# Layer 2 self-attention: negated row maxima spread once per head pair and added by VectorE before an in-place exponential

**Profile.** The page is one execution under the profiler, slowest core; times in us unless marked ns, Lnnn a source line. Parts: engine busy times, 40 slices in busy tenths (PEclk is TensorE's granted clock), DMA queues, the critical chain, the costliest instruction groups (busy, mean ns, idle before and its releaser), DMA issues.

```text
span 2127.3 us, 33822 instructions
## 1 busy us (share of the span) xinstructions
PE 2015.8 (95%) x14074; PEld 763.2 (36%) x14074; DVE 1393.0 (65%) x1911; ACT 1225.8 (58%) x1535; POOL 751.7 (35%) x464
## 2 busy tenths in 40 slices
PE   7999999999899898889999999999999998888897
PEld 3433333333455322223333333333345553222232
DVE  6787877765787668875464544445445667878652
ACT  3444444444577577777664454444456666766785
POOL 2476666676866100000004444554551210000000
PEclk8999999999999899999999999999999999999999
DMA  8000000000100110000000000000000000000000
GB/s 199 2 1 1 2 1 1 1 1 1 41 1 1 33 26 1 1 1 2 1 16 1 1 1 1 1 1 1 1 1 1 1 2 1 1 1 1 1 6 15
DMA packets 30265, 19.72 MB, mean 9 GB/s; under 512 B 21089, under 2 KB 27169, under 8 KB 29729
## 3 DMA queue, kind: packets, MB, share of 16 engines
q1 hardware_dynamic: 28992, 15.92, 3.0%
q10 hardware_dynamic: 1120, 1.64, 0.2%
HBM read 16.51 MB, written 1.05 MB: 8 GB/s over the span
## 4 chain that ended last, share of the span: by engine, by line
PE 79%; DVE 9%; ACT 8%; issue 3%; POOL 1%; DMA 1%; SPq 0%; DVEq 0%; POOLq 0%; ACTq 0%
PE banks L1490 13%; PE banks L1440 11%; PE banks L1467 10%; PE banks L1375 8%; PE banks L1498 6%; PE banks L1525 5%; DVE neg_max L1897 5%; ACT probs L1710 4%; PE banks L1543 4%; PE banks L1420 3%; PE banks L1473 3%; PE banks L1550 2%; PE banks L1358 2%; PE banks L1448 2%; PE banks L1363 2%
## 5 line engine op out<-in xcount | busy, mean ns | idle before, releaser
L1897 DVE TENSOR_REDUCE neg_max<-banks 128x2 f32<-128x1024 f32 (+1 forms) x640 | 712.8, 1133 | 271.9 <-PE banks L1440 271.1
L1710 ACT ACTIVATE probs<-banks 128x1024 f32<-128x1024 f32 (+1 forms) x576 | 573.0, 1025 | 304.6 <-PE banks L1473 227.1
L2044 POOL TENSOR_TENSOR probs<-probs 128x1024 f32<-128x1024 f32 x192 | 455.4, 2404 | 305.2 <-PE banks L1490 292.1
L1440 PE MATMUL banks<-qk 64*128 64x512 bf16 (+1 forms) x2048 | 307.1, 386 | 30.0 <-DVE neg_max L1897 12.7
L1467 PE MATMUL banks<-qk 64*128 64x512 bf16 (+1 forms) x2048 | 303.5, 383 | 25.4 <-ACT probs L1710 11.1
L2048 POOL TENSOR_TENSOR heads_out<-heads_out,recip 128x512 f32<-128x512 f32 x32 | 40.5, 1266 | 675.4 <-ACT recip L1728 675.4
L1490 PE MATMUL banks<-probs,vs 128*32 128x512 f32 x2048 | 246.2, 598 | 0.0
L2022 POOL TENSOR_TENSOR rope_buf<-rope_buf 128x512 f32<-128x512 f32 (+1 forms) x104 | 128.4, 1247 | 165.9 <-DVE rope_buf L1848 165.8
L1467 PEld LDWEIGHTS banks<-qk 64*128 64x128 bf16 (+1 forms) x2048 | 88.3, 93 | 265.1 <-issue 87.6
L1440 PEld LDWEIGHTS banks<-qk 64*128 64x128 bf16 (+1 forms) x2048 | 90.3, 94 | 251.5 <-issue 85.5
L1835 DVE TENSOR_TENSOR rope_buf<-banks,wide_cross 128x1024 f32<-128x1024 f32 x96 | 114.2, 1211 | 50.2 <-PE banks L1375 47.3
(11 more groups left out here) (179 smaller groups left out, 2699.0 us busy)
## 6 DMA issues: line engine op xcount, KB each, us to landing
wide_cross<-cross_in SPq DMA_DIRECT2D x2, 1536.0 KB, 7.8
region<-kept_in SPq DMA_DIRECT2D x2, 768.0 KB, 4.1
wide_self<-self_in SPq DMA_DIRECT2D x1, 1536.0 KB, 6.5
xs<-x_in SPq DMA_DIRECT2D x4, 256.0 KB, 9.8
wide_cross<-kept_in SPq DMA_DIRECT2D x2, 512.0 KB, 6.9
wide_self<-self_in SPq DMA_DIRECT2D x16, 64.0 KB, 7.2
wide_cross<-cross_in SPq DMA_DIRECT2D x16, 64.0 KB, 7.6
out<-xs SPq DMA_DIRECT2D x4, 256.0 KB, 2.5
```

What stands on the lines that cost most here:

```text
L1440: last = nc.tensor.matmul(to, q_side(G, st.p, ql)[rows, q * P:(q + 1) * P], k_side(G, st.p, kl)[rows, 0:nk], start=n == 0, stop=n == len(t ...
L1710: last = nc.scalar.activation(probs[0:a.nk, st.slot, :, :], banks[0:a.nk, st.fill.bank:st.fill.bank + 2, :], ACT.Exp, scale=a.scale)
L1897: last = nc.vector.tensor_reduce(to, src, AXIS_X, ALU.max, negate=True)
L2044: last = nc.gpsimd.tensor_tensor(so_far, so_far, probs[:, G.probs[st.p, st.t].slot, :, :], ALU.add)
```

**Starting point.**

| | before |
|---|---|
| time, median of three | 2127.44 us |
| the profiled execution: its own time / its span | 2129.12 / 2127.3 us |
| granted TensorE clock, mean | 0.978 |
| PE (TensorE matmul) busy | 2015.8 us, 95% |
| DVE (VectorE) busy | 1393.0 us, 65% |
| ACT (ScalarE) busy | 1225.8 us, 58% |
| POOL (GpSimd) busy | 751.7 us, 35% |
| share of TensorE in the chain that ended last | 79% |

**Task.**

```python
h = _ada_ln(x, t, n1_w, n1_b)
q = (h @ q1).reshape(4, 512, 16, 64);  k, v likewise from h
sim = jnp.einsum('bihd,bjhd->bhij', q, k) * 64 ** -0.5
attn = jax.nn.softmax(sim, axis=-1)
x = jnp.einsum('bhij,bjhd->bihd', attn, v).reshape(4, 512, -1) @ o1_w + o1_b + x
```

**Change tried.** For this attention alone (`lifted`), the one-mask product is taken out of the score units. It runs once per head pair into its own two banks (`lift`), ScalarE copies it to SBUF (`raise`, into buffers that are idle in this layer), VectorE adds it to each score unit on the way from PSUM to `probs` (`less`), and the exponential runs in place in `probs`. The score banks are now freed by the VectorE add, not by the exponential. The key of the value products is moved from 1.0 to 2.5 us behind the end of their scores.

```diff
+        self.lifted = self.name == "L2s"
+VD = 2.5
+    if a.lifted:
+        for p in range(2):
+            lkey = (t0 - 5.0) + 0.5 * p
+            spare = old2.lessened[p] if old2 and old2.a.lifted else None
+            lift = pl.add("lift", "pe", lkey, 216, [G.shift], mode="row64", banks=2, G=G, p=p)
+            raised = pl.add("raise", "act", lkey + 0.01, 905, [lift, spare], G=G, p=p)
+            raised.frees, raised.lift, raised.spare = [lift], lift, spare
+            G.raised[p] = raised
-    sc, mode = (876, "row64") if a.wide else (222, "row32")
+    sc, mode = (657 if a.lifted else 876, "row64") if a.wide else (222, "row32")
...
-            ex = pl.add("exp", "act", key + 0.01, 905, [fill], G=G, p=p, t=t)
-            ex.frees = [fill]
+            if a.lifted:
+                fill.need.append(G.raised[p])
+                less = pl.add("less", "dve", key + 0.005, 1141, [fill, G.raised[p]], G=G, p=p, t=t)
+                less.frees, less.fill, less.raised = [fill], fill, G.raised[p]
+                ex = pl.add("exp", "act", key + 0.01, 930, [less], G=G, p=p, t=t)
+                ex.less, less.read_by, G.lessened[p] = less, ex, less
+            else:
+                ex = pl.add("exp", "act", key + 0.01, 905, [fill], G=G, p=p, t=t)
+                ex.frees = [fill]
...
-        key = t0 + L * (t + 1) / a.tiles + 1.0
+        key = t0 + L * (t + 1) / a.tiles + (VD if a.lifted else 1.0)
...
+        def raised(G, p):
+            return (rope_buf if G.par == 0 else hqk)[:, p, :, :]
...
-                        if a.wide:
+                        if a.wide and not a.lifted:
                             for j in range(2):
                                 rows = slice(64 * j, 64 * j + 64)
                                 last = nc.tensor.matmul(banks[0:nk, st.bank + j, :], one_mask[rows, st.p, 0:nk],
                                                         shift[rows, G.par, :], start=False, stop=True)
+                    elif kind == "lift":
...
+                        for j in range(2):
+                            rows = slice(64 * j, 64 * j + 64)
+                            last = nc.tensor.matmul(banks[:, st.bank + j, :], one_mask[rows, st.p, :],
+                                                    shift[rows, G.par, :], start=True, stop=True)
...
+                    elif kind == "raise":
...
+                        last = nc.scalar.activation(raised(G, st.p), unit(st.lift), ACT.Identity)
+                    elif kind == "exp" and a.lifted:
...
+                        lifted = probs[:, st.less.slot, :, :]
+                        last = nc.scalar.activation(lifted, lifted, ACT.Exp, scale=a.scale)
...
+                    elif kind == "less" and a.lifted:
...
+                        last = nc.vector.tensor_tensor(probs[:, st.slot, :, :], unit(st.fill), raised(G, st.p), ALU.add)
```

More of the change, by code:

```diff
@@ L91, in __init__ @@
         self.rope = self.layer == 0
-        self.turned = self.wide and self.cross
         self.keys = NC if self.cross else N
@@ L97, in __init__ @@
         self.name = f"L{self.layer}{'c' if self.cross else 's'}"
+        self.turned = self.wide and self.cross
+        self.lifted = self.name == "L2s"
         self.biased = self.name in ("L1c", "L3s")
@@ L109, in __init__ @@
         self.maxima, self.scored, self.probs, self.V, self.turned = [], [], {}, [], {}
+        self.raised, self.lessened = {}, {}
         self.parts = self.rows = None
@@ L639, in turned_unit @@
     G.turned[p, "less"], G.turned[p, "scale"] = less, scale
-    G.probs[p, 0] = keep
+    G.probs[p, 0] = less.read_by = keep
     G.scored.append(red.fill)
@@ L903, in schedule @@
                         continue
-                if kind == "less" or kind == "exp" and not st.a.turned:
+                if kind == "less" or kind == "exp" and not (st.a.turned or st.a.lifted):
                     slot = None
@@ L978, in schedule @@
                 G = st.G
+                if kind == "less":
+                    st.read_by.slot = st.slot
                 if G.a.turned:
-                    G.probs[st.p, 0].slot = st.slot
                     slots[st.slot] = ("free", [G.V[0]])
@@ L1458, in _ @@
                             pe.wait_ge(*done(pl.clear))
-                        if fresh("pe", G.shift):
+                        if not a.lifted and fresh("pe", G.shift):
                             pe.wait_ge(*done(G.shift))
+                        for x in G.low if a.lifted else ():
+                            if fresh("pe", x):
+                                pe.wait_ge(*done(x))
                         lo, nk = st.t * P, a.nk
@@ L1468, in _ @@
                                                         k_side(G, st.p, kl)[rows, lo:lo + nk],
-                                                        q_side(G, st.p, ql)[rows, :], start=n == 0, stop=not a.wide)
-                        if a.wide:
+                                                        q_side(G, st.p, ql)[rows, :], start=n == 0,
+                                                        stop=n == len(terms) - 1 and (a.lifted or not a.wide))
+                        if a.wide and not a.lifted:
                             for j in range(2):
@@ L1474, in _ @@
                                                         shift[rows, G.par, :], start=False, stop=True)
+                    elif kind == "lift":
+                        if fresh("pe", G.shift):
+                            pe.wait_ge(*done(G.shift))
+                        if fresh("pe", pl.clear):
+                            pe.wait_ge(*done(pl.clear))
+                        for j in range(2):
+                            rows = slice(64 * j, 64 * j + 64)
+                            last = nc.tensor.matmul(banks[:, st.bank + j, :], one_mask[rows, st.p, :],
+                                                    shift[rows, G.par, :], start=True, stop=True)
                     elif kind == "values":
@@ L1687, in _ @@
                         last = nc.scalar.activation(shift[:, G.par, :], bank(G.rows), ACT.Identity)
+                    elif kind == "raise":
+                        if fresh("act", st.spare):
+                            act.wait_ge(*done(st.spare))
+                        if fresh("act", st.lift):
+                            act.wait_ge(*done(st.lift))
+                        last = nc.scalar.activation(raised(G, st.p), unit(st.lift), ACT.Identity)
+                    elif kind == "exp" and a.lifted:
+                        if fresh("act", st.less):
+                            act.wait_ge(*done(st.less))
+                        lifted = probs[:, st.less.slot, :, :]
+                        last = nc.scalar.activation(lifted, lifted, ACT.Exp, scale=a.scale)
                     elif kind == "exp" and a.turned:
@@ L1897, in _ @@
                         last = nc.vector.tensor_reduce(to, src, AXIS_X, ALU.max, negate=True)
+                    elif kind == "less" and a.lifted:
+                        for x in st.slot_after:
+                            if fresh("dve", x):
+                                dve.wait_ge(*done(x))
+                        if fresh("dve", st.raised):
+                            dve.wait_ge(*done(st.raised))
+                        if fresh("dve", st.fill):
+                            dve.wait_ge(*done(st.fill))
+                        last = nc.vector.tensor_tensor(probs[:, st.slot, :, :], unit(st.fill), raised(G, st.p), ALU.add)
                     elif kind == "less":
```

**Estimate beforehand.** TensorE was taken to bound the kernel in layer 2 self-attention. From 2127.4 us, 20.7 us net of matmuls saved and 4 us given back made about 2111 us, range 2103 to 2124 us.

**Outcome.** The kernel now needs 1.2% more time.

The changed kernel takes 2151.99 us (median of four, 2148.23 to 2156.64); the kernel before took 2128.11 us beside it. The ratio is 1.0115, 95% interval 1.0098 to 1.0132: slower by about 24 us, where 17 us faster was predicted. The profiled execution took 2148.23 us with a span of 2146.4 us and a mean granted clock of 0.980.

What follows compares the result with a forecast made beforehand.

Steps and rivals of the forecast that it cites:

- TensorE bounds the stage, and what leaves it shortens the kernel.: Layer 2 self-attention: TensorE busy 50.00 of every 50.00 us; work leaving it shortens the kernel unless another engine takes over.
- 128 x 0.216 us removed, 32 x 0.216 us added, net 20.7 us.: Layer 2 score units: shift matmuls removed, 27.6 us; spread pairs added, 6.9 us; net 20.7 us off TensorE.
- VectorE goes to 41 of 50 us, and that load is bearable because layer 0's self-attention carries it with TensorE at 49.95 of 50.: Layer 2: 128 adds take VectorE from 25 to about 41 us in 50; bearable, as layer 0 runs at 34 to 41.
- The 32 lifts cost 6.9 us of TensorE, and ScalarE has room for 32 copies.: Layer 2: 32 spread pairs add 6.9 us on TensorE; 32 evictions of 1.02 us bring ScalarE to about 26 in 50.
- Small gaps and a worse packing at both ends give back 3 to 5 us.: Layer 2 stage: small TensorE gaps and worse packing at both ends give back 3 to 5 us; the sum uses 4.
- The strongest way to end slower: VectorE frees pairs late, TensorE idle 2 us in each of 16 groups, about 2140 us.: Layer 2: VectorE frees the four PSUM pairs late, TensorE idles 33 us, kernel about 2140 us; slower given 0.11.

**Why the prediction was wrong.**

The main cause of the measured outcome: TensorE's own work in the stage fell as forecast, and it then stood waiting for almost twice what was saved, above all because VectorE emptied its PSUM bank pairs too late. The figures are of one window, from the first to the last row-sum add of layer 2 on GpSimd, 454.8 us before and 470.8 us after. Its matmuls at their own pace (the pitch) fell from 453.5 to 434.9 us; the time beyond that in which TensorE started nothing (the standstill) rose from 0.9 to 35.5 us. About 31 of the 35.5 us ended with an operation of VectorE, 5 us with one of ScalarE.

1. *TensorE bounds the stage, and what leaves it shortens the kernel.* Right. With the two shift matmuls of each unit gone and nothing in their place the kernel took 2108.12 us, 20 us less than before, for 27.6 us of matmuls.
2. *128 x 0.216 us removed, 32 x 0.216 us added, net 20.7 us.* Right: 18.6 us of pitch in the window, which leaves out the stage's edges.
3. *VectorE goes to 41 of 50 us, and that load is bearable because layer 0's self-attention carries it with TensorE at 49.95 of 50.* The load came out at 38 to 39 and the conclusion failed. It is the first of two steps that failed. With the adds and in-place exponentials but no spreading, the kernel took 2136.37 us, 28 us above the one with nothing in place of the shift matmuls, and TensorE stood 22.0 us in place of 6.8. As many reductions on SBUF data, which keep no bank, cost about the same (2138.04 us), and adds over half the columns in the changed kernel's own order gave 11.7 us back (2140.34 us). So it is work on VectorE, in bursts. The chain that ended last shows them: a unit of maxima or of scores takes TensorE 0.65 us and VectorE 1.13 us, and both kinds now go through VectorE. Before, the scores went to ScalarE, and a pair of one unit of each asked TensorE for 1.5 us and VectorE for 1.13; now it asks TensorE for 1.3 us and VectorE for 2.26. Where such units stand next to each other in the order, TensorE runs at VectorE's pace as soon as the four bank pairs are full, and the slack in VectorE's average does not come back. The scheduler also favours the adds over the maxima (it counts their key 20 us lower), and filled maxima that stand behind adds keep their pairs until these are done; adds without that favour were not tried, so the share of this order in the loss stays open. Why layer 0 bears a like share with 2.6 us of standstill in 400 us was not tested; in its order the extra operations hang on projections, and its score units still go to ScalarE.
4. *The 32 lifts cost 6.9 us of TensorE, and ScalarE has room for 32 copies.* The second failure. With lifts (the spread matmuls) and copies and no adds the kernel took 2134.32 us, 26 us above the one without either; in the window 18.0 us, of which 6.3 us are the lifts' pitch and 11.7 us standstill. ScalarE was at 25 to 29 of 50 us there, but where two copies and the exponentials behind them follow each other it empties a bank pair each 0.92 us, and TensorE's units, which take 0.65 us, started 0.91 to 1.07 us apart. At least 7 us of the added standstill came before steps that do not read what was waited for, so they are waits for a bank pair; the rest can be these or the hop from lift to copy to first score unit. In the whole changed kernel the copies end only 3.3 us of the standstill, and cutting them to 32 of 512 columns shortened the window by 2.9 us; there, lifts and copies added 19.4 us to the window mostly as more waiting for VectorE, and by which path is not settled.
5. *Small gaps and a worse packing at both ends give back 3 to 5 us.* This is the term of the sum that came out of the two failures: 34.6 us of standstill in the window in place of 3 to 5. The term had no row behind it, and the range, which ended at 2124 us, rested on it.
6. *The strongest way to end slower: VectorE frees pairs late, TensorE idle 2 us in each of 16 groups, about 2140 us.* That was the main mechanism and near its size, 35.5 / 16 = 2.2 us a group, but ending slower at all had been given a chance of 0.11. It held the adds alone responsible: taken one by one the adds lengthened the window by 15.4 us and the lifts with their copies by 18.0 us.

The window gives 16.0 of the 24 us. The profiled execution as a whole is 19.1 us longer, so 3.1 us lie outside the window; the medians differ by some 5 us more, where the other executions of the changed kernel ran at a lower mean granted clock (0.979 to 0.972 against 0.980).

The busy share of TensorE shows about half of it. It is 48.52 and 47.90 of 50 us in the stretches from 1250 and from 1350 us, 3 to 4% idle, while the standstill is 35.5 of 470.8 us, 7.5%. The Trainium skill, Perfetto Trace Analysis, section Identifying the Most-Contended Engine, says that matmul busy time is not a good measure of how close TensorE is to its peak, because matmuls are pipelined, and points to the weight loads' busy share, among others; here that agrees: the loads went from 18.8 and 18.9 us to 16.8 and 15.9 us in the same two stretches, down by 2.0 and 3.1 us. The loads that were taken out make up about 1.0 us of that (10.4 us in 400 us before, three quarters of them gone).

**What to carry to other kernels.**

Before work is moved from a saturated engine to a half idle one, compare the two paces step by step: for each kind of unit that one engine fills and another empties, the filler's time against the emptier's, in the worst run that the order has, and count how many buffers lie between them. An average of 80% is no promise. Price a new producer-consumer hop (fill, copy, use) by more than its busy time on the saturated engine: here a hop of 0.2 us on TensorE cost 18.0 / 32 = 0.56 us in the window, in the kernel without adds. And look at which of its jobs the emptier serves first: one that frees a buffer the filler waits for, or another.

**What the runs showed of the hardware.**

VectorE operations of 128x1024 fp32 that follow each other start 1.13 us apart, although each is recorded as 1.21 to 1.23 us long; this held for maxima and adds from PSUM and for the reductions on SBUF data alike, so in a burst the mean length times the count overstates VectorE's time by some 0.09 us an operation; the busy time of the rows does not count the overlap twice. The Trainium skill, VectorE: DVE Perf Modes, section The TRN2 errata — SBUF-src ops pay a fixed extra latency per instruction, gives (N + 151)/0.96 ns for an fp32 add, which for 1024 would be an estimate of 1224 ns; the recorded 1215 to 1218 ns agree, the pitch in a burst is shorter.

The matmul rows hide short standstills: a unit of six matmuls is recorded as 0.81 to 0.82 us, while the next one can start 0.65 us after it, so some 0.16 us of waiting behind each unit looks busy.
